# Early work of the feed-forward part in the last head pair's attention

## The diff under test

The last pair's attention gets new side tasks for the first two of the four feed-forward tiles:

- Units of two 128-token blocks are loaded, added (GpSimd), normalised (statistics and scaling on VectorE, the root on ScalarE), transposed in 16 tasks `fT`, and mixed with GpSimd's differences. The result is stored to `x1_spill` and loaded again for the residual.
- 12 tasks `fK` make the relu products: all 8 of the first tile, the first 4 (`NK1`) of the second. VectorE does relu and square there.
- The ring `pt` has 16 places in the last pair in place of 24, since the buffers of the mixed tiles lie in its other 8 places. Other buffers of attention and feed-forward now share memory as well.
- In all pairs the boundary tasks `bS` and `bV` get later deadlines, and `SLACK` is 7 in place of 5.

What is left of the feed-forward part follows a new order. GpSimd's difference is replaced there by a product `mu * x` on ScalarE and one VectorE operation with `1 - mu`. The residual and the output stand in the tile's own buffer, and a bank of the second products is released after the first of the two VectorE operations. The order of the weight loads changes, and the relu weights are now waited for by themselves.

```diff
+NR7 = 16
 NXB = 3
 PACE = [16 * kt if kt < 4 else 64 + 25 * (kt - 4) // 2 for kt in range(16)]
-SLACK = 5
+SLACK = 7
+LDLAT = 26
+UNIT = 12
+MIXAT = 3
+NK1 = 4
...
-            out.append((("bS", 4 * p + i), 1, w + 20, w + 90 + 12 * i,
+            out.append((("bS", 4 * p + i), 1, w + 20, w + 205 + 4 * i,
                         [(("bS", 4 * p + i - 1), 1)] if i else []))
-            out.append((("bV", 4 * p + i), 1, w + 20, w + 150 + 12 * i,
+            out.append((("bV", 4 * p + i), 1, w + 20, w + 240 + 3 * i,
...
-            out.append((("bx", 0), 1, w + 100, w + 230, [(("bV", 4 * p + 3), 30)]))
+            out.append((("bx", 0), 1, w + 40, w + 80, [(("bV", 4 * p + 3), 30)]))
+            out += self.first_tiles(w)
+        return out
+
+    def first_tiles(self, w):
+
+
+        out = []
+        for j in range(2):
+            for i in range(8):
+                m = 8 * j + i
+                b = [(("T1", NQU - 4 + j), LDLAT + (UNIT if i >= 4 else 0))]
+                if j == 1:
+                    b.append((("fT", 7), MIXAT + 3 * NCC + 1))
+                if i:
+                    b.append((("fT", m - 1), 1))
+                out.append((("fT", m), 1, w + 64, w + 200 + 100 * j + i, b))
+            for oc in range(NCC if j == 0 else NK1):
+                m = 8 * j + oc
+                b = [(("fT", 8 * j + 7), MIXAT + (3 - j) * NCC + 1)]
+                if j == 1:
+                    b.append((("fK", 7), 3 + 2 * NCC + 1))
+                if oc:
+                    b.append((("fK", m - 1), 1))
+                out.append((("fK", m), 2, w + 64, w + 250 + 100 * j + oc, b))
...
+    nb = ([a1[:, i * 2048:(i + 1) * 2048].bitcast(F32) for i in range(3)]
+          + [a2[:, 9216 + i * 2048:11264 + i * 2048].bitcast(F32) for i in range(2)])
+    x1T = a1[:, 6144:14352].bitcast(F32)
+    x1T3 = x1T.rearrange("p (c t) -> p c t", c=NCC)
+    krelu = a1[:, 14352:14864]
+    xr = [pt[:, 16384:20480], a2[:, 0:4096], a2[:, 4096:8192], pt[:, 8192:12288]]
+    xk = [pt[:, 20480:24576], pt[:, 20480:24576], a2[:, 8192:12288], pt[:, 12288:16384]]
+    kact = [kact0[:, :], xt[:, 8192:12288]]
+    ry = a2[:, 12288:13312].bitcast(F32)
+    dx = [bvb_sb[:, i * 512:(i + 1) * 512] for i in range(2)]
...
+        return n % NR if n < NCH - WIN else (n - (NCH - WIN)) % NR7
...
+    unit_at = {}
+    for u in range(4):
+        unit_at[done["T1", NQU - 4 + u // 2] + 3 + u % 2 * UNIT] = u
+    UNIT_ST = 21
+    mix_at = {done["fT", 7] + MIXAT + 3 * cc: (0, cc) for cc in range(NCC)}
+    m1 = max(done["fT", 15] + MIXAT, done["fK", 7] + 3)
+    mix_at.update({m1 + 2 * cc: (1, cc) for cc in range(NCC)})
+    mix_end = {done["fT", 7] + MIXAT + 3 * NCC - 2: 0, m1 + 2 * NCC - 1: 1}
...
+            def load_unit(u):
+
+                j = u // 2
+                t = NQU - 4 + j
+                sp.wait_ge(cx_out[j % 2], 16 * (t // 2 + 1))
+                for b in range(2):
+                    m = 2 * u + b
+                    if m >= 4:
+                        sp.wait_ge(g_mm, use["fT", 2 * m - 7] + 1)
+                        sp.wait_ge(n_out[m % 4], 16)
+                    else:
+                        sp.wait_ge(g_ev, use["bx", 0] + 1)
+                    sp.dma_start(out=nb[1 + m % 4], in_=ctx_sp[m * 128:(m + 1) * 128, :]
+                                 ).then_inc(n_c_in[m % 4], 16)
+                for b in range(2):
+                    m = 2 * u + b
+                    if m > 0:
+                        sp.wait_ge(n_add, m)
+                    sp.dma_start(out=nb[0], in_=x_own_d[m * 128:(m + 1) * 128, :]
+                                 ).then_inc(n_x_in, 16)
...
+            def first_hidden(m, part, parts):
+                g = ps_g[use["fK", m] % 2]
+                j, oc = m // 8, m % 8
+                if part == 0 and oc == 0:
+                    pe.wait_ge(fw_in[0], 16)
+                    pe.wait_ge(f_mix, j + 1)
+                per = NCC // parts
+                for cc in range(part * per, (part + 1) * per):
+                    r = pe.matmul(g[:, :], wk2[:, cc * D + oc * 128:cc * D + oc * 128 + 128],
+                                  xk[j][:, cc * 512:(cc + 1) * 512],
+                                  start=(cc == 0), stop=(cc == NCC - 1))
+                if part == parts - 1:
+                    r.then_inc(g_mm, 1)
...
+            def unit_root(u):
+                act.wait_ge(n_mv, 2 * u + 2)
+                act.activation(lnm[:, 52:54], lnm[:, 44:48].rearrange("p (s x) -> p s x", x=2)
+                               [:, :, 1], AF.Ln, bias=epsv_sb[:, 0:1], scale=1.0)
+                act.drain()
+                act.activation(lnm[:, 54:56], lnm[:, 52:54], AF.Exp, bias=0.0, scale=-0.5
+                               ).then_inc(n_rs, 1)
...
+            def first_dx(j, cc):
+                m = 8 * j + cc
+                pool.wait_ge(f_col, j + 1)
+                if m >= 2:
+                    pool.wait_ge(f_dxf, m - 1)
+                pool.tensor_tensor(dx[m % 2], x1T3[:, cc, 1:513], x1T3[:, cc, 0:512],
+                                   ALU.subtract).then_inc(f_dx, 1)
...
+            def first_mix(j, cc):
+                m = 8 * j + cc
+                dve.wait_ge(f_dx, m + 1)
+                if j == 0:
+                    dve.scalar_tensor_tensor(
+                        xr[0][:, cc * 512:(cc + 1) * 512], dx[m % 2],
+                        mur_sb[:, cc:cc + 1], x1T3[:, cc, 0:512], ALU.mult, ALU.add)
+                dve.scalar_tensor_tensor(
+                    xk[j][:, cc * 512:(cc + 1) * 512], dx[m % 2],
+                    muk_sb[:, cc:cc + 1], x1T3[:, cc, 0:512], ALU.mult, ALU.add
+                ).then_inc(f_dxf, 1)
+
+            def fk_out(m):
+                j, oc = m // 8, m % 8
+                dve.tensor_scalar(krelu, ps_g[use["fK", m] % 2][:, :], 0.0, None, ALU.max
+                                  ).then_inc(g_ev, 1)
+                dve.drain()
+                dve.tensor_tensor(kact[j][:, oc * 512:(oc + 1) * 512], krelu, krelu,
+                                  ALU.mult)
...
+    ORDER = [("R", 0), ("K", 1), ("O", 0), ("T", 2), ("R", 1), ("O", 1), ("R", 2),
+             ("K", 2), ("T", 3), ("O", 2), ("R", 3), ("K", 3), ("O", 3)]
...
+            def scaled(i):
+
+                mu = mur_sb if TMP[i][0] == "r" else muk_sb
+                act.drain()
+                for cc in range(NCC):
+                    m = 8 * i + cc
+                    if m >= 2:
+                        act.wait_ge(f_tmpf, m - 1)
+                    act.activation(dx[m % 2], x1T3[:, cc, 1:513], AF.Identity, bias=0.0,
+                                   scale=mu[:, cc:cc + 1]).then_inc(f_tmp, 1)
...
+            scaled(0)
+            gate_out(0)
+            hidden_out(1)
+            normalise(2)
+            x1T_out(2)
+            scaled(1)
+            scaled(2)
+            gate_out(1)
+            out_norm(0, 0, 4)
+            gate_out(2)
+            out_norm(1, 0, 4)
+            normalise(3)
+            hidden_out(2)
+            x1T_out(3)
+            scaled(3)
+            scaled(4)
+            gate_out(3)
+            out_norm(2, 0, 4)
+            hidden_out(3)
             for s in range(4):
+                out_norm(3, s, 1)
...
+            def mix(i):
+                kind, j = TMP[i]
+                dst, om, signal = ((xr, omr_sb, f_xr), (xk, omk_sb, f_xk))[kind == "k"]
                 for cc in range(NCC):
+                    m = 8 * i + cc
+                    dve.wait_ge(f_tmp, m + 1)
                     dve.scalar_tensor_tensor(
+                        dst[j][:, cc * 512:(cc + 1) * 512], x1T3[:, cc, 0:512],
+                        om[:, cc:cc + 1], dx[m % 2], ALU.mult, ALU.add).then_inc(f_tmpf, 1)
+                dve.drain().then_inc(signal, 1)
...
-                    dve.tensor_tensor(y_sb[:, o:o + 512], ps_m[u % 6][:, :],
-                                      r_sb[:, i * 512:(i + 1) * 512], ALU.mult)
+                        dve.wait_ge(f_yln, 4 * j)
+                    dve.tensor_tensor(ry, ps_m[u % 6][:, :],
+                                      r_sb[j % 2][:, i * 512:(i + 1) * 512], ALU.mult
+                                      ).then_inc(f_ed, 1)
                     dve.drain()
-                    dve.tensor_tensor(y_sb[:, o:o + 512], y_sb[:, o:o + 512],
-                                      cg[j % 3][:, o:o + 512], ALU.add).then_inc(f_ed, 1)
+                    dve.tensor_tensor(x1[j][:, o:o + 512], ry, x1[j][:, o:o + 512], ALU.add)
                     dve.drain()
...
-            stats(0)
             mix(0)
-            for j in range(NT):
-                if j + 1 < NT:
-                    stats(j + 1)
-                    mix(j + 1)
-                second_out(j)
+            stats(2)
+            second_out(0)
+            column(2)
+            mix(1)
+            mix(2)
+            second_out(1)
+            stats(3)
+            column(3)
+            dve.wait_ge(f_out[0], 64)
+            mix(3)
+            mix(4)
```

(172 more changed lines are left out.)

296 lines of the change are left out of this document (149 added, 147 removed).

## The computation

```python
def reference(x, Wq, bq, Wk, bk, Wv, bv, W_r, W_k, W_v, mu_r, mu_k):   # x [2, 8192, 1024]
    # attention: 16 heads of 64, rotary embedding on q and k, softmax, no output projection
    x = layernorm(x + softmax(rope(x@Wq+bq) @ rope(x@Wk+bk).T / 8) @ (x@Wv+bv))
    # feed-forward: x_prev is x shifted by one token
    xr = mu_r * x + (1 - mu_r) * x_prev
    xk = mu_k * x + (1 - mu_k) * x_prev
    r = sigmoid(xr @ W_r.T)
    k = square(relu(xk @ W_k.T))
    return layernorm(x + r * (k @ W_v.T))
```

## The kernel as it stood

| what | us |
|---|---|
| time, median of 3 runs (2671.41 to 2856.71) | 2675.67 |
| profiled execution, its own time | 2679.51 |
| its span (slowest core; the cores have 2657.4 to 2678.0) | 2678.0 |
| TensorE matmul busy | 2315.2 (86%) |
| ScalarE busy | 2315.6 (86%) |
| VectorE busy | 1040.1 (39%) |
| GpSimd busy | 263.0 (10%) |
| exponentials of attention (L692), 2048 of them | 2118.4 |

### One profiled run, no edit

How to read it: one execution, slowest core, us unless ns; L and a number is a source line. 1 busy time by engine, 2 the same in 40 slices (tenths; PEclk the granted TensorE clock), 3 DMA queues, 4 the chain that set the end, 5 groups by cost and what they waited for, 6 DMA issues and landing times.

```text
span 2678.0 us, 74109 instructions; the slowest of 8 cores (2657.4 to 2678.0 us)
## 1 busy us (share of the span) xinstructions
PE 2315.2 (86%) x28696; PEld 1099.6 (41%) x28696; DVE 1040.1 (39%) x2190; ACT 2315.6 (86%) x2314; POOL 263.0 (10%) x267
## 2 busy tenths in 40 slices
PE   4679898999899989998999899989998877717777
PEld 2434443444344434443444344434443333303333
DVE  3544332433243324332433243324332111145664
ACT  3469899999999999999999999999999999914444
POOL 1111110100010001000100010001000000024310
PEclk9889999999999999999999999999999999958889
DMA  9987661233123212221232122312220500040201
GB/s 262 327 162 149 148 182 57 84 104 104 57 85 103 102 57 68 104 104 57 84 104 104 57 84 90 105 58 73 96 104 6 100 5 6 6 161 32 95 32 63
DMA packets 66563, 252.99 MB, mean 94 GB/s; under 512 B 7092, under 2 KB 23732, under 8 KB 47414
## 3 DMA queue, kind: packets, MB, share of 16 engines
q1 hardware_dynamic: 62342, 218.89, 24.2%
q0 software_dynamic: 3888, 29.36, 6.6%
HBM read 244.03 MB, written 33.56 MB: 104 GB/s over the span
## 4 chain that ended last, share of the span: by engine, by line
PE 54%; ACT 24%; issue 9%; DVE 5%; DMA 3%; DVEq 2%; ACTq 1%; SPq 1%; POOL 0%; POOLq 0%
ACT pt L692 22%; PE ps_s L610 16%; PE ps_x L629 10%; PE ps_g L430 8%; PE ps_g L442 7%; PE ps_g L509 6%; DMA pt<-xT 2%; PE ps_g L455 1%; DVE xk_sb L1299 1%; PE ps_m L1123 1%; PE ps_g L551 1%; PE ps_g L473 1%; DVE xr_sb L1296 1%; DVE y_sb L1319 1%; SPq L389 1%
## 5 line engine op out<-in xcount | busy, mean ns | idle before, releaser
L692 ACT ACTIVATE pt<-ps_s,mhat 128x1024 bf16<-128x1024 f32 x2048 | 2118.4, 1115 | 68.4 <-PE ps_s L610 60.8
L610 PE MATMUL ps_s<-qT,kT 64*64 64x512 bf16 x8192 | 839.2, 396 | 152.9 <-ACT pt L692 147.4
L629 PE MATMUL ps_x<-pt,v_sb 64*64 64x512 bf16 x4096 | 634.5, 378 | 1.6 <-ACT pt L692 1.0
L629 PE MATMUL ps_y<-pt,v_sb 64*64 64x512 bf16 x4096 | 624.6, 378 | 1.1 <-issue 1.1
L610 PEld LDWEIGHTS ps_s<-qT,kT 64*64 64x64 bf16 x8192 | 263.5, 103 | 759.3 <-issue 714.9
L864 DVE TENSOR_TENSOR ssum<-ps_g,ssum 128x512 f32<-128x512 f32 x224 | 155.0, 692 | 440.7 <-PE ps_g L509 422.4
L430 PE MATMUL ps_g<-xt,w_sb 128*128 128x512 bf16 x1024 | 271.2, 391 | 59.1 <-ACT xt L681 48.8
L722 POOL TENSOR_TENSOR ksq<-kT 128x512 bf16<-128x512 bf16 x128 | 132.8, 1037 | 1592.7 <-DVE kT L775 1420.8
L442 PE MATMUL ps_g<-w_sb,xt 128*128 128x128 bf16 x4096 | 272.4, 220 | 12.2 <-DVE kpre L790 6.2
L629 PEld LDWEIGHTS ps_x<-pt,v_sb 64*64 64x64 bf16 x4096 | 236.3, 106 | 100.2 <-issue 13.0
L509 PE MATMUL ps_g<-pt,ones_sb 128*32 128x512 bf16 x4096 | 270.7, 384 | 1.1 <-issue 1.1
(11 more groups left out here) (138 smaller groups left out, 1467.6 us busy)
## 6 DMA issues: line engine op xcount, KB each, us to landing
xt<-xT_spill SPq DMA_DIRECT2D x96, 1024.0 KB, 5.2
pt<-xT SPq DMA_DIRECT2D x16, 2048.0 KB, 15.6
cs_sb<-cs SPq DMA_DIRECT2D x128, 256.0 KB, 2.8
xt<-xT POOLq DMA_DIRECT2D x16, 1024.0 KB, 13.4
xT_spill<-xt SPq DMA_DIRECT2D x16, 1024.0 KB, 8.7
ctx_spill<-ctxn SPq DMA_DIRECT2D x32, 256.0 KB, 2.4
xo<-x_own SPq DMA_DIRECT2D x4, 2048.0 KB, 9.1
out<-y_sb SPq DMA_DIRECT2D x16, 512.0 KB, 2.9
```

The costliest lines, as they stand in the source:

```text
L610: r = pe.matmul(ps_s[n % 2][half * 64:half * 64 + 64, h * 512:(h + 1) * 512], kT[p % 2][h * 64:h * 64 + 64, c * 128 + half * 64:c * 128 + ...
L629: r = pe.matmul(acc[h * 64:h * 64 + 64, :], v_sb[p % 2][half * 64:half * 64 + 64, c * 128 + h * 64:c * 128 + h * 64 + 64], pt[half * 64:ha ...
L692: act.activation(pt[:, g % NR * 1024:(g % NR + 1) * 1024], ps_s[g % 2][:, :], AF.Exp, bias=mhat[:, g // WIN:g // WIN + 1], scale=0.125).th ...
```

## Expected

The prediction took ScalarE to bound the last pair's attention, and engines taking turns to bound the feed-forward part. It summed 2676 - 118 (shorter part) + 10 (longer attention) = 2568 us, range 2545 to 2600.

## Timing with the edit

The kernel now needs 4.5% less time.

The changed kernel takes 2561.07 us (median of 10 runs, lowest 2548.08), the kernel before 2676.59 in the runs beside them (10, lowest 2671.41). The ratio is 0.9548, 95% interval 0.9527 to 0.9568, so about 121 us less. The profiled execution took 2550.87 us, its slowest core 2549.2.

A forecast was written before the change was run, and what follows sets the result against it.

The forecast's parts named there:

- ScalarE binds attention, TensorE has room in the last pair: Last pair's attention: ScalarE busy 286.02 of 293 us, TensorE 219.03, so TensorE has 74 us to spare.
- 35 us of TensorE work leave the part, 172.8 stay: Feed-forward part: relu products (21.0 us) and transposes (14.2) leave, 35.2 us in all; TensorE keeps 172.8 us there.
- Against it, I allow 10 us: Last pair's attention: 10 us added for roots with table changes and waits of ScalarE.
- About 217 us: Feed-forward part: 4 us last context transposes, 172.8 TensorE work and 40 stalls, in place of 335; gain 118 us.
- three of 12 to 14 us: Feed-forward part: three stalls from second products' evictions and mixes waiting behind them, 40 us in all.
- The mixes of tiles 2 and 3 wait behind an eviction: Feed-forward part, VectorE: these mixes stand behind an eviction; counted within the three stalls of 12 to 14 us.
- The way to no gain, 28 new tasks that each hold the exponentials for 4 us: Last pair's attention: new tasks in TensorE's fixed order hold the exponentials, 112 us in all, giving 2680 us.

## Review

### Why the prediction was right, and where its terms missed

The main cause of the 121 us: the feed-forward part no longer begins with 75.2 us in which its first tile is loaded, added, normalised, transposed and mixed while TensorE works 9.8 us. The first gate product starts 8.0 us after attention's end. The feed-forward part took 335.4 us with the new plan of attention alone and its own code unchanged. With the preparation of the first tile left out, in the old order of work, it took 290.0 us; with tile 1's left out too, 253.7. With the preparation really done in attention and the new order, but the relu products behind it, the part took 253.6. With those early as well and the loads of x issued first it took 234.2, and the changed kernel, which issues them later, 241.6. So the 93.8 us between 335.4 and 241.6 are 81.8 for the preparation of two tiles together with the new order, and 19.4 for the relu products, less 7.4 that the order of loads gives away. The first of these is a sum of two: behind the first gate product the new order took 9.2 us more than the old one (246.8 and 237.6 us), which the late start of the old one (16.8 us behind attention's end in place of 7.2) made up for.

A second cause is worth about a quarter of the whole: the plan that places the small tasks (projections, row sums, boundary tasks) between the scores in all pairs of heads. Tried alone it took 37.2 us off attention, of which the new tasks in the last pair give 5.3 back.

- **ScalarE binds attention, TensorE has room in the last pair: right.** The moved relu products and transposes (25.7 and 10.5 us of TensorE) stand there, and attention with it is 5.3 us longer than with the same plan and without it (2145.9 and 2140.6 us); the same attention in the run with the loads of x first gives 10.6. The prediction had 10. The Trainium skill, "Perfetto Trace Analysis", Optimization Strategy, says of kernels in which the most-contended engine changes over time that "performance may be improved by interleaving those regimes"; the trace agrees, with 93 us off the second stage for 5 to 11 us on the first.
- **35 us of TensorE work leave the part, 172.8 stay: right.** Measured busy: 171.5 us from the first gate product on, 174.8 with the last context work ahead of it.
- **"Against it, I allow 10 us" for attention, and nothing to its credit: wrong.** This step failed. The prediction gave the later deadlines of the boundary tasks and the larger slack of the plan no term at all. Before, ScalarE waited 114 times for scores in the six middle pairs; after, 24 times. The likely reason is that projections, sums and boundary tasks no longer fall into neighbouring windows so often. The deadlines alone, in the kernel before, took 25.6 us off attention, deadlines and slack 37.2. The net in attention was -31.9 us, against the forecast's +10.
- **"About 217 us" for the part: too low by 25.** Attention's end was followed by 241.6 us in the median, 241.9 on the slowest core. There the start took 8.0 us in place of 4, TensorE's work behind it 171.5 in place of 172.8, and its idle time 62.4 us in place of 40, so the stalls, put at three of 12 to 14 us, are the term that was mis-sized. One was of that size (12.1 us). Three waits for evictions of second products had 18.0 us together, and with the loads of x put first the part was 7.4 us shorter. The rest are small waits: 5.7 us at the transposes, 5.4 for free banks in ten pieces, 4.6 and 3.8 for ScalarE's relu results, and pieces that the list does not name. The kernel before had 61.8 us of idle time in the same stretch, which would have been the better estimate. This account is read from rows; only the order of loads was tried.
- **The mixes of tiles 2 and 3 wait behind an eviction: right in kind, once.** VectorE mixed tile 2 right behind its evictions for tile 0, ScalarE's scaling for that tile went in step with it, and so the gate results of tile 1 waited for ScalarE and TensorE stood 12.1 us, as estimated (12 to 14). Tile 3 brought no such wait.
- **The way to no gain, 28 new tasks that each hold the exponentials for 4 us, did not come about.** They cost attention 5 to 11 us in all, not 112.

The two missed terms have opposite signs (42 us in attention, 25 in the part), so the sum, 2568 us, came within 7 us of the measured 2561, by luck and not by its terms. The new order of work behind the first gate product brings nothing of its own, which was not forecast either way.

### What to carry to other kernels

When a stage begins with a long chain of load, norm and transpose and the stage before it is bound by another engine, look at the chain's latency first. Here it was most of the gain; the matrix work that moved along was worth only its own duration (19.4 us), and with the first tile's preparation alone left out, 12.8 us more of the second's showed. In a kernel with planned side work, a changed deadline acts in every repetition of the plan: count how often the binding engine waits per repetition, and give that a term of its own in the sum. For the idle time of a stage that mostly stays as it is, begin with what the trace of before shows there (61.8 us here, 62.4 after). Check that a load on an in-order queue does not stand behind a wait that it doesn't need.

### What the runs showed that was not expected

One VectorE addition of two SBUF tiles took 6.76 us in place of 0.69, at the moment when GpSimd added four blocks in a row (VectorE's and GpSimd's timelines of the changed kernel; start us, us, engine, line):

```profile
2356.18 0.69 DVE L1592 TENSOR_TENSOR a<-ps_m,pt 128x512 f32<-128x512 f32 x1
2356.97 6.76 DVE L1596 TENSOR_TENSOR pt<-a,pt 128x512 f32<-128x512 f32 x1
...
2365.18 0.69 DVE L1596 TENSOR_TENSOR pt<-a,pt 128x512 f32<-128x512 f32 x1
```

```profile
2353.80 9.38 POOL L1541 TENSOR_TENSOR v_sb<-a,v_sb 128x1024 f32<-128x1024 f32 x4
```

It ended at 2363.73 us, 0.55 after GpSimd's last one (2363.18), and it lasted over more than two of GpSimd's 2.35 us additions. VectorE's product with one input in PSUM (the first row) took 0.69 us beside the same work. The Trainium skill, "SBUF — State Buffer", SBUF: two separate sides, says that a VectorE operation with two SBUF inputs and a GpSimd operation that reads SBUF share a port pair, which the one that starts first holds for its whole instruction while the other is fully blocked. The row agrees that the waiting one is blocked and not slowed in proportion, since it ended 0.55 us after GpSimd's row. But it was held over more than the one GpSimd instruction that had begun before it: the second of the four was running when it started, and it ended behind the fourth. Before the change such an overlap cost 2.76 us an operation, the length of one GpSimd addition there. Why the two cases differ was not tried.
